# Three row buffers in place of two, attention spread over a whole strip, and edge products issued in pairs, in a graph-attention layer

**Profile.** The page is one execution under the profiler, slowest core; times in us unless marked ns, Lnnn a source line. Parts: engine busy times, 40 slices in busy tenths (PEclk is TensorE's granted clock), DMA queues, the critical chain, the costliest instruction groups (busy, mean ns, idle before and its releaser), DMA issues. The chain is left out here.

```text
span 4275.9 us, 90075 instructions
## 1 busy us (share of the span) xinstructions
PE 3598.1 (84%) x21236; PEld 3134.2 (73%) x21236; DVE 3103.3 (73%) x9417; ACT 2389.9 (56%) x5065; POOL 3089.8 (72%) x3265
## 2 busy tenths in 40 slices
PE   5788888888888888888888888888888888888868
PEld 4677777777777777777777777777777767777757
DVE  7577777767777777777777777777777777777756
ACT  5455555555555555555555555555555555555535
POOL 3777777777777777777777777777777777777746
PEclk8778777878887888888788888878888888888788
DMA  6533333333343333433433334334333343343334
GB/s 175 126 84 79 79 86 79 79 84 80 80 88 79 87 80 79 89 80 80 86 80 85 83 80 88 80 82 86 79 85 81 79 89 79 80 88 80 80 117 126
DMA packets 206196, 374.57 MB, mean 88 GB/s; under 512 B 74871, under 2 KB 140552, under 8 KB 197816
## 3 DMA queue, kind: packets, MB, share of 16 engines
q0 software_dynamic: 103136, 217.83, 24.1%
q1 hardware_dynamic: 102100, 154.28, 15.4%
q10 hardware_dynamic: 704, 0.20, 0.0%
HBM read 346.20 MB, written 25.88 MB: 87 GB/s over the span
## 5 line engine op out<-in xcount | busy, mean ns | idle before, releaser
L437 POOL DMA_INDIRECT work<-table_dram,meta x3125 | 2955.3, 946 | 1028.6 <-issue 879.2
L575 PE MATMUL ps<-work,selmem 128*128 128x133 f32 x12500 | 2177.3, 333 | 209.8 <-DVE U L897 114.5
L575 PEld LDWEIGHTS ps<-work,selmem 128*128 128x128 f32 x12500 | 1920.6, 232 | 349.1 <-DVE U L897 268.3
L897 DVE TENSOR_TENSOR U<-U,ps 128x266 f32 x3125 | 1326.4, 424 | 602.6 <-PE ps L575 507.3
L1089 ACT ACTIVATE selmem<-selmem 128x768 f32<-128x768 f32 x1125 | 895.3, 796 | 1306.2 <-PE ps L575 1272.2
L1083 ACT ACTIVATE selmem<-iota,ncrel 128x256 f32<-128x256 f32 x3125 | 1354.6, 493 | 0.0
L527 PE MATMUL ps<-we,work 64*128 64x132 f32 x6250 | 1185.4, 329 | 37.5 <-DVE work L747 26.9
L527 PEld LDWEIGHTS ps<-we,work 64*128 64x128 f32 x6250 | 941.9, 220 | 223.0 <-issue 99.9
L747 DVE TENSOR_TENSOR work<-work,ps 128x396 f32<-128x396 f32 x1125 | 589.8, 524 | 203.4 <-DMA work<-table_dram,meta 196.8
L877 DVE TENSOR_TENSOR work<-work,ps 128x384 f32<-128x384 f32 x1125 | 576.1, 512 | 0.0
L561 PE MATMUL ps<-r,hot 1*128 1x4 f32 x250 | 60.5, 310 | 166.7 <-DVE r L853 162.3
(11 more groups left out here) (114 smaller groups left out, 1939.0 us busy)
## 6 DMA issues: line engine op xcount, KB each, us to landing
work<-in_ef SPq DMA_DIRECT2D x125, 800.0 KB
work<-table_dram,meta POOLq DMA_INDIRECT x3125
seg<-in_seg SPq DMA_DIRECT2D x125, 50.8 KB
table_dram<-U SPq DMA_DIRECT2D x12, 528.0 KB, 3.9
neigh_dram<-U SPq DMA_DIRECT2D x1, 6272.0 KB, 25.1
U<-neigh_dram SPq DMA_DIRECT2D x24, 256.0 KB, 3.1
out_h<-selmem SPq DMA_DIRECT2D x24, 256.0 KB, 2.5
meta<-in_meta SPq DMA_DIRECT2D x125, 37.5 KB
```

The costliest lines, as they stand in the source:

```text
L437: pool.indirect_dma_start(G[q][:, t, 0:TW], None, table, bass.IndirectOffsetOnAxis(ap=meta_sb[q][:, t:t + 1], axis=0)).then_inc(s_gat[q][c ...
L575: mm = pe.matmul(agg_ps[t % 3][:, b * UW:(b + 1) * UW], sel[cc % 3][:, t - cc * CT, b * P:(b + 1) * P], G[pe_slot[0]][:, t, :], start=True ...
L897: dve.tensor_tensor(two, two, agg_ps[t % 3][:, 0:2 * UW], ALU.add).then_inc(s_acc, 1)
```

**Timings so far.**

| What | Value |
|---|---|
| Median of three runs | 4293.75 us (4286.59 to 4301.75) |
| The profiled execution | 4277.65 us, span 4275.9 us |
| TensorE (PE) busy, weight loads (PEld) | 3598.1 us (84%), 3134.2 us (73%) |
| VectorE (DVE) busy | 3103.3 us (73%) |
| ScalarE (ACT) busy | 2389.9 us (56%) |
| GpSimd (POOL) busy | 3089.8 us (72%) |
| Granted TensorE clock, mean | 0.818 of full speed |

**Task.**

```python
h = relu(layernorm(x))
x_proj = (concat([h[src], edge_attr], 1) @ W_proj.T + b_proj).reshape(-1, 4, 32)
e = sum(x_proj * attn_vec, -1)                       # 4 heads
ex = exp(e - segment_max(e, dst)[dst])
alpha = ex / segment_sum(ex, dst)[dst]
h_neigh = segment_sum(x_proj * alpha[:, :, None], dst)
y = relu((h_neigh + h) @ W_out.T + b_out)
out = x + layernorm(y) * gamma + beta
```

**Modification.** A third row buffer is added, with a third buffer for the node numbers and offsets of a strip; a gather now waits for the sums of the strip three before it, and the nine chunks of a strip's sums are all made two periods after its gathers are added. The attention steps, which fell in the first six rounds of a period, are spread over all nine. Edge features of even and odd chunks lie in the lower and upper 64 partitions, loaded by three transfers, and the edge products of two chunks are issued alternately from the two halves into two of three PSUM banks. The logits share a bank with the small results, and the cut minima are transposed for one head and copied to the others. Rows are weighted two chunks ahead of their sums, not one. The loops hold six strips, not four.

```diff
...
 CT = 3
 CHUNKS = -(-TILES // CT)
-LAG = 6
+PAIRS = CHUNKS // 2
+EW = (TILES - PAIRS * CT) * P
+LEAD = 2
 BIG = 1.0e30
 EPS = 1e-5
-UNROLL = 4
+UNROLL = 6
...
 
-        e_ps = ps[0:2]
-        agg_ps = ps[2:5]
-        lt_ps, pw_ps, sm_ps = ps[5], ps[6], ps[7]
+        e_ps = ps[0:3]
+        agg_ps = ps[3:6]
+        pw_ps, sm_ps = ps[6], ps[7]
+        lt_ps = ps[7][:, 512 - P:512]
+        CI, FC = 2 * GH + 2 * TILES, 2 * GH + 2 * TILES + 2
+        assert FC + HEADS <= 512 - P
 
 
...
+        WK = max(3 * TILES * UW + 2 * EW, 4 * SE + 1, NC * D)
         work = sb("work", [P, WK])
-        G = [work[:, q * TILES * UW:(q + 1) * TILES * UW].rearrange("p (t w) -> p t w", w=UW) for q in range(2)]
-        ef_sb = [work[0:ED, 2 * TILES * UW + q * SE:2 * TILES * UW + (q + 1) * SE] for q in range(2)]
+        G = [work[:, q * TILES * UW:(q + 1) * TILES * UW].rearrange("p (t w) -> p t w", w=UW) for q in range(3)]
+        ef_sb = [work[:, 3 * TILES * UW + q * EW:3 * TILES * UW + (q + 1) * EW] for q in range(2)]
         ncrel_all = sb("ncrel_all", [P, TILES, NS])
-        boff = [sb(f"boff{q}", [1, TILES], I32) for q in range(2)]
-        meta_sb = [sb(f"meta{q}", [P, 3 * TILES], I32) for q in range(2)]
...
-            def loads(s, q):
+            def load_meta(s, r):
+
+                if not isinstance(s, int) or s >= 3:
+                    sp.wait_ge(s_add, (s - 2) * CHUNKS)
+                    settle(sp)
+                    sp.wait_ge(s_id, (s - 2) * 2)
+                settle(sp)
+                sp.dma_start(meta_sb[r][:], meta[bass.ds(s, 1)].rearrange("o p m -> (o p) m")).then_inc(s_meta[r], 16)
+
+            def loads(s, q, r, more=True):
 
                 peel = isinstance(s, int)
-                if not peel or s >= 2:
-                    sp.wait_ge(s_add, (s - 1) * CHUNKS)
-                    settle(sp)
-                    sp.wait_ge(s_id, (s - 1) * 2)
-                settle(sp)
-                sp.dma_start(meta_sb[q][:], meta[bass.ds(s, 1)].rearrange("o p m -> (o p) m")).then_inc(s_meta[q], 16)
+                if more:
+                    load_meta(s + 1, (r + 1) % 3)
                 if not peel or s >= 2:
                     sp.wait_ge(s_e, (s - 1) * CHUNKS)
                 settle(sp)
-                sp.dma_start(ef_sb[q], ef[bass.ds(s, 1)].rearrange("o d e -> (o d) e")).then_inc(s_ef[q], 16)
-                if not peel or s >= 2:
-                    sp.wait_ge(s_acc, (s - 1) * TILES)
+                edges = ef[bass.ds(s, 1)].rearrange("o d e -> (o d) e")
+                paired = edges[:, 0:2 * PAIRS * CT * P].rearrange("d (g b e) -> d g b e", b=2, e=CT * P)
+                for b in range(2):
+                    sp.dma_start(ef_sb[q][b * ED:(b + 1) * ED, 0:PAIRS * CT * P].rearrange("d (g e) -> d g e", e=CT * P),
+                                 paired[:, :, b, :]).then_inc(s_ef[q], 16)
+                sp.dma_start(ef_sb[q][0:ED, PAIRS * CT * P:EW], edges[:, 2 * PAIRS * CT * P:SE]).then_inc(s_ef[q], 16)
+                if not peel or s >= 3:
+                    sp.wait_ge(s_acc, (s - 2) * TILES)
                 if peel and s == 0:
...
-            def gathers(s, q, turn):
-
-                pool.wait_ge(s_meta[q], (turn + 1) * 16)
+            def gathers(s, r, turn):
+
+                pool.wait_ge(s_meta[r], (turn + 1) * 16)
                 for c in range(CHUNKS):
-                    if not isinstance(s, int) or s >= 2:
-
-                        pool.wait_ge(s_agg, (s - 2) * TILES + chunk_tiles(c)[-1] + 1)
+                    if not isinstance(s, int) or s >= 3:
+
+                        pool.wait_ge(s_agg, (s - 3) * TILES + chunk_tiles(c)[-1] + 1)
                     settle(pool)
                     for t in chunk_tiles(c):
...
-            def edge_part(s, q, turn, c):
-
-                peel = isinstance(s, int)
-                if c == 0:
-                    pe.wait_ge(s_ef[q], (turn + 1) * 16)
-                if not peel or s * CHUNKS + c >= 2:
-                    pe.wait_ge(s_add, s * CHUNKS + c - 1)
-                bank = e_ps[(q * CHUNKS + c) % 2]
-                for i, t in enumerate(chunk_tiles(c)):
-                    mm = pe.matmul(bank[:, i * TW:(i + 1) * TW], ef_sb[q][:, t * P:(t + 1) * P], we[:],
-                                   start=True, stop=True)
+            def edge_tile(q, c, i):
+
+                b, g = c % 2, c // 2
+                rows = slice(b * ED, (b + 1) * ED)
+                cols = slice((g * CT + i) * P, (g * CT + i + 1) * P)
+                return pe.matmul(e_ps[c % 3][:, i * TW:(i + 1) * TW], ef_sb[q][rows, cols], we[rows, :], start=True, stop=True)
+
+            def edge_pair(s, q, turn, g):
+
+                if g == 0:
+                    pe.wait_ge(s_ef[q], (turn + 1) * 48)
+                if not isinstance(s, int) or s * CHUNKS + 2 * g > 1:
+                    pe.wait_ge(s_add, s * CHUNKS + 2 * g - 1)
+                for i in range(CT):
+                    low = edge_tile(q, 2 * g, i)
+                    high = edge_tile(q, 2 * g + 1, i)
+                low.then_inc(s_e, 1)
+                high.then_inc(s_e, 1)
+
+            def edge_rest(s, q):
+
+                pe.wait_ge(s_add, s * CHUNKS + 2 * PAIRS - 2)
+                for i, t in enumerate(chunk_tiles(2 * PAIRS)):
+                    mm = edge_tile(q, 2 * PAIRS, i)
                 mm.then_inc(s_e, 1)
...
-            def period(s, q, turn, new=True, att=True, old=True, cur=True, more=True):
+            def period(s, q, r, turn, new=True, att=True, old=True, cur=True, more=True):
 
                 for c in range(CHUNKS):
-                    if c < LAG and old:
-                        pe_slot[0] = q
-                        sums(s - 2, c + CHUNKS - LAG)
-                    if c >= LAG and cur:
-                        pe_slot[0] = 1 - q
-                        sums(s - 1, c - LAG)
-                    if new and c + 1 < CHUNKS:
-                        edge_part(s, q, turn, c + 1)
+                    if old:
+                        pe_slot[0] = (r + 1) % 3
+                        sums(s - 2, c)
+                    if att and c % 2 == 0:
+                        attention(s - 1, c // 2)
+                    if new and c % 2 and c // 2 + 1 < PAIRS:
+                        edge_pair(s, q, turn, c // 2 + 1)
+                    if new and c == 2 * PAIRS - 1:
+                        edge_rest(s, q)
                     if more and c + 1 == CHUNKS:
-                        edge_part(s + 1, 1 - q, turn + q, 0)
-                    if att and c in (0, 1, 2, 4, 5):
-                        attention(s - 1, {0: 0, 1: 1, 2: 2, 4: 3, 5: 4}[c])
-
-            edge_part(0, 0, 0, 0)
-            period(0, 0, 0, att=False, old=False, cur=False)
-            period(1, 1, 0, old=False)
...
+                                    sm_ps[0:1, 0:2 * GH].rearrange("o (k h t) -> o k h t", k=2, h=HEADS))
+                    dve.tensor_copy(ext[0:1, 1::2, :, 1:TILES + 1],
+                                    sm_ps[0:1, 2 * GH:2 * GH + 2 * TILES].rearrange("o (k t) -> o k t", k=2)
+                                    .unsqueeze(2).to_broadcast([1, 2, HEADS, TILES])).then_inc(s_car, 1)
+                if c == 3 and part == 1:
                     dve.wait_ge(s_car, 4 * u + 1)
                     if later:
                         dve.wait_ge(s_r, 5 * u)
                     dve.tensor_tensor_scan(carry[0:1, 0, 0:EX], flat[1], flat[0], -BIG, ALU.add, ALU.max).then_inc(s_car, 1)
...
-                if c == 3 and part == 3:
...
-                if c == 3 and part == 4:
...
+                    dve.tensor_copy(G[r][:, :, D:TW],
                                     pw_ps[:, 0:GH].rearrange("p (h t) -> p t h", h=HEADS)).then_inc(s_pc, 1)
...
-                if c == 5 and part == 4:
+                if c == 8 and part == 2:
...
-
-
-                if old and offs is None:
-                    offs = offsets(q, turn - 1)
+            def period(s, q, r, turn, turn3, new=True, att=True, old=True, cur=True):
+
+                offs = None
                 for c in range(CHUNKS):
-                    v, tiles = None, []
-                    if c < LAG and old:
-                        v, tiles = s - 2, chunk_tiles(c + CHUNKS - LAG)
-                    if c == LAG and cur:
-                        if isinstance(s, int) and s == 1:
+                    v, tiles = s - 2, chunk_tiles(c) if old else []
+                    if c == 0 and old:
+                        if isinstance(s, int) and s == 2:
                             dve.wait_ge(s_z, 16)
-                        offs = offsets(1 - q, turn - 1 + q)
-                        rescale(s - 1, offs[0])
-                    if c >= LAG and cur:
-                        v, tiles = s - 1, chunk_tiles(c - LAG)
+                        offs = offsets((r + 1) % 3, turn3 - (r < 2))
+                        rescale(v, offs[0])
                     if len(tiles) > 0:
                         accumulate(v, tiles[0], offs)
```

(133 more changed lines are left out.)

80 lines of the change are left out of this document (44 added, 36 removed).

**Estimate beforehand.** The prediction took GpSimd's gathers as the bound, 31.2 us a strip. Savings of 49 us in waits and 5 us in gaps, less 8 us at the end, took 46 us off 4293.75: 4248 us, between 4222 and 4292 us.

**Effect.** Run time went down by 1.3%.

The changed kernel takes 4239.76 us (median of four runs, 4228.86 to 4244.03) against 4292.28 us before in the same comparison (4286.59 to 4301.75). The ratio is 0.9872, with a 95% interval of 0.9846 to 0.9898: faster by 1.3%, 52.5 us. The profiled execution has a span of 4227.1 us (before 4275.9) and a mean granted TensorE clock of 0.842 (before 0.818).

A forecast was written before the change was run, and what follows sets the result against it.

The forecast's parts named there:

- The bound: Strips: GpSimd's gathers set the pace, 1.25 us start to start, 31.2 us a strip; only GpSimd's standing time can be won.
- The third buffer gives the sums a whole strip of slack and takes the waits away.: GpSimd's waits for sums: the third buffer should remove nearly all of the 49 us above the normal gaps.
- TensorE needs less: 13.6 + 7.8 + 3 us a strip.: TensorE in each strip: sums 13.6 us, edge products 7.8, small transposes some 3, less than the gathers' 31.2 us.
- The edge products: TensorE's paired edge products: even if two run at once and save 4 us a strip, gathers do not wait directly for TensorE.
- Eighteen rounds behind the last gather in place of 15: Kernel's end: more rounds of sums lengthen the scatter's 44.2 us wait by a fifth, costing about 8 us.
- The term for GpSimd's other gaps: GpSimd's issue gaps: earlier node numbers and fewer loop turns should save some 5 us of some 40 us.
- the 54 us counted: GpSimd's idle time before gathers: 49 us of waits for sums plus 5 us of other gaps, expected to go.
- The total of 46 us: Whole kernel: 49 + 5 - 8 = 46 us off 4293.75 us.
- The other side: TensorE's clock: slower pace in a third of strips, 3 us lost each, about 4370 us; slower by over 0.3%: chance 0.08.

**Why the prediction was right in its time, and which of its steps were not.**

**The bound.** The prediction took GpSimd's gathers as the bound, 1.25 us from start to start and 31.2 us for a strip, and allowed the change only the time in which GpSimd stood. That was right. After the change the gathers follow each other at 1.254 us with no wait over 0.3 us, their stretch is 53.8 us shorter (3971.5 to 3917.7 us), and the kernel takes 4239.76 us, where 4248 us was forecast.

**The main cause.** GpSimd no longer waits, because the work behind the gathers now goes through in less time than 25 gathers take. With 24 gathers in each strip and not 25, the stretch of the gathers in the kernel before fell only from 3971.5 to 3937.0 us: it could not work a strip through in less than 31.5 us, just more than the 31.2 us of 25 gathers, and GpSimd had to wait for the sums now and then. With the same gathers left out of the changed kernel the stretch fell by 153.0 us, all that the missing gathers had cost: it needs no more than 30.1 us. The whole gain is the difference between a pace of 31.77 us (3971.5 / 125) and one of 31.34 us; what the changed kernel could do beyond that is not used. What made up the 31.5 us is shown only in part. In that run of the kernel before, GpSimd waited 285.8 us for the sums and VectorE 171.1 us for gathers, so the work of the other engines alone may have needed anything between 30.1 and 31.5 us (an estimate: the stretch without and with VectorE's waits, over 125 strips), and the two buffers the rest.

**"The third buffer gives the sums a whole strip of slack and takes the waits away."** The waits went as counted, from 49.1 us above the normal gap to 2.4, but the cause named for it is not borne out. With the third buffer in place and each gather held back to the old head start of three rounds, the kernel took 4238.22 us, and GpSimd waited no longer than the normal gap. So the rest of the change, to which the prediction gave 5 us, is enough for the whole gain, and the longer head start goes unused beside it. Whether the third buffer put alone into the kernel before would have been enough as well was not run. The 1.4 to 1.6 us a strip that VectorE waited for gathers there (171.1 us with 24 gathers, 196.8 with 25) leave that open.

**"TensorE needs less: 13.6 + 7.8 + 3 us a strip."** These are the sums, the edge products and the small transposes, and the first two were too small, as they used the quick pace for every matmul. In the kernel before, the sums took 17.4 us a strip (2177.3 us in all) and the edge products 9.5 (1185.4 us); the small matmuls took 2.5 us, in part at the same time. Between 500 and 3900 us TensorE was busy for 2911.6 us, or 27.2 us in each strip of 31.77 us, at a granted clock of 0.82, and the rest, 4.6 us a strip, was idle. Of this 1.5 us was one wait for the carries of the attention (187.2 us in 125 strips) and 1.3 us one for the rescaling factor (162.3 us). The 24.4 us of the prediction left out 2.8 us of busy time and all of the idle time, and so the kernel seemed to have 7 us to spare in a strip where it had none.

**The edge products.** Said to come off an engine that the gathers do not wait for directly: they do run two at once (12 records in 0.95 us against six in 0.94), and TensorE's busy time for them fell from 1185.4 to 654.4 us. With the products of a pair of chunks issued one half after the other they cost 831.8 us and the kernel took 4236.32 us; with that and the short head start, 4237.66 us. At this pace of the gathers the last 177 us of the edge time are worth nothing. With the short head start and every edge product made twice, the edge time was back at 1082.9 us and the kernel took 4230.11 us (the kernel before 4277.44 us beside it), so most of the saving is not needed either. But the granted clock was 0.90 between 500 and 3900 us, not 0.82, and TensorE was busy for 2787.0 us there, not 2911.6: its old load was not fully back, and the pairing is not shown to be worth nothing in the kernel before.

**Which part made the capacity.** No part that could be taken back alone matters at 25 gathers. Weighting one chunk ahead, with the short head start and the doubled edge products, took 4235.1 us; weighting two ahead put alone into the old kernel took 4274.22 us, ratio 0.9992 (0.9972 to 1.0011). With the head start, the edge load and the weighting taken back and the first attention steps packed into four rounds again, the stretch of gathers at 24 a strip was 3804.3 us, where it is 3764.7 with the whole change and 3937.0 in the kernel before: about a quarter of the difference is lost. The rest belongs to what was not undone, which was not separated: the sums and the last attention steps in their new places (sums nine rounds behind, not six), chunk pairs over three PSUM banks, loops of six strips, the third buffer itself, and the higher granted clock (0.905 in that run, 0.823 in the kernel before with 24 gathers). The spread of the first attention steps takes away the wait for the carries (187.2 us before, 1.4 after), but the wait for the rescaling factor grew from 162.3 to 337.8 us at the same time. With these steps packed again the wait for the carries came back at 313.4 us, and only 39.6 us of the stretch were lost. So that spread is not shown to be the larger share.

**The end, the small terms and luck.** Eighteen rounds behind the last gather in place of 15 were to cost 8 us; from the last gather to the first scatter it grew from 45.2 to 48.8 us, 3.6 us. The term for GpSimd's other gaps, 5 us, was too small: they gave some 18 us. The idle time ahead of the gathers fell by 64 us in all, against the 54 us counted, and the gathers' own 3 ns more gave back 11 us, which was not foreseen. The total of 46 us came near the 52.5 us measured partly by luck, since these misses nearly cancel, and since the third buffer's term was of the right size for a cause that the change did not need.

**The other side.** The way to a slower kernel was to be a lower TensorE clock through more idle time. The opposite was measured: a granted clock of 0.842 on average, against 0.818, with TensorE busy 75% of the span, not 84%. Why it rose is not known.

**What to carry to other kernels.**

When one engine seems to set the pace and still waits a little, take some of its work away and see whether the time follows: here it followed in one kernel (153.0 us of 153) and hardly in the other (34.5 of 154), though GpSimd was busy for 72 and 73% of the span in the two. Where two limits lie this close (31.5 and 31.2 us a strip), only the distance to the second can be won, here from 31.77 to 31.34 us a strip, whatever a change saves beyond it. When the suspected engine waits, look also at who waits for it: waits both ways, as in the kernel before, do not tell slow engines from too few buffers. Keeping a new buffer and taking back only its head start tells whether the new kernel needs it; whether the buffer alone would have been enough has to be tried in the old kernel.

**What was not expected of the hardware.**

- Matmuls from different halves of the partitions overlap in part even without strict turns: with three from one half and then three from the other, 12 records took 1.27 us, against 0.95 us in turn and 1.88 us for two times six from one half, all at a granted clock of 1.00.
- With more work on TensorE its granted clock was higher: with each edge product made twice (and the short head start) it was 0.884 on average, against 0.842 with each made once and 0.840 with the short head start alone, and the busy time of the sums fell from 1935.9 to 1781.9 us between 500 and 3900 us. The doubled products cost TensorE 208.5 us more busy time there, and not the 370 us by which their own group grew.
